# Reciprocal roots as powers on POOL, and stacks of 128 rows, in a two-block AdaLN transformer kernel

**Profiler page.** One profiled execution on the slowest core, in us unless ns is written; L12 is line 12 of the kernel. 1 busy time (PEld: TensorE's weight loads), 2 busy tenths in 40 slices (PEclk: granted clock), 3 DMA queues, 4 the chain that ended last, 5 costly groups with the idle time before them and its releaser, 6 DMA issues. The chain is left out here.

```text
span 4682.1 us, 82305 instructions
## 1 busy us (share of the span) xinstructions
PE 3766.3 (80%) x20833; PEld 2213.4 (47%) x20833; DVE 2934.0 (63%) x8376; ACT 2448.2 (52%) x7044; POOL 834.8 (18%) x968
## 2 busy tenths in 40 slices
PE   4788888888878878888787888888788887887876
PEld 3444444445444444444454454454444444444543
DVE  3666666565665666666656666666666666666665
ACT  2545546455554645546455464555545555464553
POOL 0212212021120211202112021211202112021120
PEclk9889989898898989989899898988989989898987
DMA  2010000101001010000100001000010100001001
GB/s 72 1 44 5 23 25 2 45 4 33 15 5 42 4 43 5 22 24 4 44 5 22 26 2 44 5 23 25 2 45 4 44 5 22 24 4 44 3 14 32
DMA packets 120031, 100.15 MB, mean 21 GB/s; under 512 B 13730, under 2 KB 109324, under 8 KB 119436
## 3 DMA queue, kind: packets, MB, share of 16 engines
q1 hardware_dynamic: 119532, 94.26, 7.0%
HBM read 51.50 MB, written 41.94 MB: 20 GB/s over the span
## 5 line engine op out<-in xcount | busy, mean ns | idle before, releaser
L1048 ACT ACTIVATE probs<-banks,negmax 128x128 f32<-128x128 f32 (+1 forms) x1536 | 626.0, 428 | 334.3 <-DVE negmax L1237 333.0
L1062 ACT ACTIVATE probsT<-banks 128x384 f32<-128x384 f32 (+1 forms) x1056 | 506.5, 526 | 438.3 <-PE banks L856 237.3
L754 POOL TENSOR_TENSOR probsT<-rz,one_col 128x256 f32<-128x256 f32 x384 | 233.8, 614 | 1902.6 <-DVE rz L1243 1902.6
L1236 DVE TENSOR_REDUCE negmax<-banks 128x1 f32<-128x128 f32 x768 | 218.7, 285 | 501.1 <-PE banks L844 496.6
L856 PE MATMUL banks<-ident,probs 128*128 128x128 f32 x2304 | 366.6, 295 | 167.7 <-DVE qk_sin L1247 115.3
L717 POOL TENSOR_TENSOR qk_cos<-qk_cos,qk_sin 128x512 f32<-128x512 f32 x256 | 324.9, 1269 | 933.3 <-DVE qk_sin L1344 933.3
L892 PE MATMUL banks<-wqkv_b,shifted 128*128 128x512 f32 x768 | 409.8, 650 | 64.8 <-DVE shifted L1325 61.8
L1213 DVE TENSOR_REDUCE neg_c<-banks 128x2 f32<-128x512 f32 x512 | 339.1, 684 | 110.1 <-PE banks L792 103.3
L856 PEld LDWEIGHTS banks<-ident,probs 128*128 128x128 f32 x2304 | 267.1, 148 | 279.9 <-issue 177.3
L844 PE MATMUL banks<-kT,qT 64*128 64x128 f32 (+1 forms) x3072 | 380.8, 369 | 0.0
L869 PE MATMUL banks<-probsT,v_ab 128*64 128x256 f32 (+1 forms) x3072 | 360.0, 358 | 0.0
(11 more groups left out here) (172 smaller groups left out, 7075.3 us busy)
## 6 DMA issues: line engine op xcount, KB each, us to landing
bounce<-probs SPq DMA_DIRECT2D x192, 192.0 KB, 2.8
k_heads<-bounce SPq DMA_DIRECT2D x128, 288.0 KB
x_in<-in_x SPq DMA_DIRECT2D x32, 128.0 KB, 2.1
out_x<-x_out SPq DMA_DIRECT2D x32, 128.0 KB, 1.9
wqkv_b<-in_wqkv_b SPq DMA_DIRECT2D x1, 1536.0 KB
k_heads<-in_c_rows SPq DMA_DIRECT2D x32, 48.0 KB
k_heads<-neg_rows SPq DMA_DIRECT2D x64, 12.0 KB
wqkv_a<-in_wqkv_a SPq DMA_DIRECT2D x1, 768.0 KB
```

The source lines that it names most:

```text
L754: g.tensor_tensor(spread_rz(L).rearrange("p t (a d) -> p t a d", d=DH), both, one_col[:].unsqueeze(2).unsqueeze(3).broadcast_to([P, NT, 2, ...
L1048: last = f(pair_probs[L][:, b, cols], ps(L, f"S{p}.{a}")[:, cols], ACT.Exp, bias=negmax[L][:, b, t:t + 1], accum_out=z[L][:, b, t:t + 1])
L1062: f(dst, src, func).then_inc(sem_taken(L, name), 1)
L1236: v.tensor_reduce(negmax[L][:, b, 0:1], both[:, a, 0:P], AX_X, ALU.max, negate=True)
```

**Starting point.**

| | before |
|---|---|
| time, median of 3 | 4683.96 us |
| profiled execution: its time, its span | 4683.94 us, 4682.1 us |
| PE busy | 3766.3 us (80%), 20833 matmuls |
| DVE busy | 2934.0 us (63%) |
| ACT busy | 2448.2 us (52%) |
| POOL busy | 834.8 us (18%), 968 instructions |
| mean granted TensorE clock | 0.89 |

**Computes.**

```python
h = _layernorm(x, axis=-1) * (1 + ca) + sa
x = x + ga * _L0_attn_ref(h, ...)            # stage A: causal attention, 8 heads of 64
h = _layernorm(x, axis=-1) * (1 + cb) + sb
x = x + gb * _L0_ffn_ref(h, ...)             # stage B: two layers, below
...
h = _layernorm(x, axis=-1) * (1 + ca) + sa
x = x + ga * _L1_attn_ref(h, ...)            # stage C: attention, 16 heads of 8
h = _layernorm(x, axis=-1) * (1 + cb) + sb
x = x + gb * _L1_ffn_ref(h, ...)             # stage D: gated layer with FP4 rounding
...
def l2norm(t):
    return t / jnp.clip(jnp.linalg.norm(t, axis=-1, keepdims=True), 1e-12)
def _layer(x, wqkv, qs, ksc, wo, lg, lb, w1, b1, w2, b2):
    ...
    q = l2norm(q) * qs
    k = l2norm(k) * ksc
    q, k = rotary_xpos(q, k)
    o = local_attention(q, k, v)
    x = x + o @ wo
    h = shift_token(x)
    h = (h - mu) / jnp.sqrt(var + 1e-05) * lg + lb
    ...
```

**Change tried.** POOL computes `(var + eps) ^ -0.5` in two operations and `ss ^ -0.5` in one; the ACT and DVE operations for them are gone. Stage C's stacks have their 72 rows of data first, then the 3 rows, then 53 rows of zeros, and its two score matmuls contract all 128 rows. The constant rows, now 56 instead of 3, are loaded in a step of their own (`C.rows`), after the second layer of B has left the tile. The interleaving of the two lanes is searched anew: every table in `TURNS` differs, and `SPREAD` goes from 0.8 to 0.9.

```diff
-CSTACK = CROWS + 9 * CDH
+C_DATA = 9 * CDH
+CSTACK = C_DATA + CROWS
...
-SPREAD = 0.8
+SPREAD = 0.9
...
 # sync
+            elif phase == "C.rows":
+                sp.wait_ge(*is_taken(L, i, "B1.y"))
+                sp.dma_start(k_heads[L][C_DATA:P].rearrange("p a n -> p (a n)"), a["c_rows"]).then_inc(s_stack[0][L], 16)
             elif phase == "C.stack":
                 sp.wait_ge(s_ksplit[L], 5 * i + 1)
                 n, = args
-                if n == 0:
-                    sp.wait_ge(s_ksplit[L], 5 * i + 1)
-                    sp.dma_start(k_heads[L][0:CROWS].rearrange("p a n -> p (a n)"), a["c_rows"]).then_inc(
-                        s_stack[0][L], 16)
...
 # gpsimd (POOL)
+            elif phase == "rstd":
+                k, = args
+                pool.wait_ge(s_moments[L], i * N_LN + k + 1)
+                g.tensor_tensor(rstd[L][:], mean_var[L][:, :, 1], eps_col[:].broadcast_to([P, NT]), ALU.add).then_inc(
+                    s_var[L], 1)
+                pool.wait_ge(s_var[L], i * N_LN + k + 1)
+                g.tensor_tensor(rstd[L][:], rstd[L][:], minus_half[:].broadcast_to([P, NT]), ALU.pow).then_inc(
+                    s_rstd[L], 1)
+            elif phase == "rnorm":
+                l, = args
+                n = i * DEPTH + l + 1
+                ss, rn = (t[L][:].rearrange("p u h -> p (u h)") for t in (qk_ss, qk_rn))
+                pool.wait_ge(s_ssclamp[L], n)
+                g.tensor_tensor(rn, ss, minus_half[:].broadcast_to([P, 4 * HEADS]), ALU.pow).then_inc(s_rnorm[L], 1)
...
 # tensor
-            q, k = stacks[L][0:CSTACK, 0], stacks[L][0:CSTACK, 1]
+            q, k = stacks[L][:, 0], stacks[L][:, 1]
...
 # scalar (ACT)
-            if phase == "rstd":
-
-                k, = args
-                act.wait_ge(s_moments[L], i * N_LN + k + 1)
-                f(rstd[L][:, 0, :], mean_var[L][:, :, 1], ACT.Ln, bias=eps_col[:]).then_inc(s_logvar[L], 1)
-                act.wait_ge(s_logvar[L], i * N_LN + k + 1)
-                f(rstd[L][:, 0, :], rstd[L][:, 0, :], ACT.Exp, scale=-0.5).then_inc(s_rstd[L], 1)
...
-            elif phase == "rnorm":
-
-                l, = args
-                act.wait_ge(s_ssclamp[L], i * DEPTH + l + 1)
-                f(qk_rn[L][:], qk_ss[L][:], ACT.Ln, scale=SS_SCALE).then_inc(s_logss[L], 1)
-                act.wait_ge(s_logss[L], i * DEPTH + l + 1)
-                f(qk_rn[L][:], qk_rn[L][:], ACT.Exp, scale=-0.5, bias=ss_bias[:]).then_inc(s_rnorm0[L], 1)
...
 # vector (DVE)
-            elif phase == "newton":
+            elif phase == "normed":
 
                 k, = args
-                n = 3 * (i * N_LN + k)
-                y, step = rstd[L][:, 0, :], rstd[L][:, 1, :]
-                dve.wait_ge(s_moments[L], i * N_LN + k + 1)
                 dve.wait_ge(s_rstd[L], i * N_LN + k + 1)
-                v.scalar_tensor_tensor(step, mean_var[L][:, :, 1], 1e-5, y, ALU.add, ALU.mult).then_inc(s_newton[L], 1)
-                dve.wait_ge(s_newton[L], n + 1)
-                v.scalar_tensor_tensor(step, step, -0.5, y, ALU.mult, ALU.mult).then_inc(s_newton[L], 1)
-                dve.wait_ge(s_newton[L], n + 2)
-                v.scalar_tensor_tensor(step, step, 1.5, y, ALU.add, ALU.mult).then_inc(s_newton[L], 1)
-                dve.wait_ge(s_newton[L], n + 3)
                 for t in range(NT):
                     last = v.tensor_scalar(normed[L][:, t, :], ps(L, f"tok{k}")[:, t * P:(t + 1) * P],
-                                           mean_var[L][:, t, 0:1], step[:, t:t + 1], ALU.subtract, ALU.mult)
+                                           mean_var[L][:, t, 0:1], rstd[L][:, t:t + 1], ALU.subtract, ALU.mult)
...
-                    v.tensor_scalar(qk_ss[L][:], qk_ss[L][:], 1e-24, None, ALU.max).then_inc(s_ssclamp[L], 1)
-            elif phase == "rnorm":
...
+                    ss = qk_ss[L][:].rearrange("p u h -> p (u h)")
+                    v.scalar_tensor_tensor(ss, ss, 1e-24, ss, ALU.max, ALU.max).then_inc(s_ssclamp[L], 1)
...
 # constants
-    ones = np.full((CROWS, CHEADS * T // 2), 0x3F803F80, np.uint32).view(f)
-    c["c_rows"] = np.concatenate([np.zeros_like(ones), ones], 1)
+    rows = np.zeros((P - C_DATA, 2, CHEADS * T // 2), np.uint32)
+    rows[:CROWS, 1] = 0x3F803F80
+    c["c_rows"] = rows.view(f).reshape(P - C_DATA, CHEADS * T)
```

More of the change, by code:

```diff
@@ L45 @@
 EXP_LN_SET = 6
-SS_SCALE = 2.0 ** 17
 def pair_steps():
@@ L151, in norm_phases @@
 def norm_phases(k):
-    return [("tok", k), ("stats", k), ("rstd", k), ("newton", k), ("feat", k), ("norm_out", k)]
+    return [("tok", k), ("stats", k), ("rstd", k), ("normed", k), ("feat", k), ("norm_out", k)]
 def out_phases(tag):
@@ L170 @@
 BEFORE_B1 = out_phases("B0") + geglu_phases(0) + rotary_phases(1)
-BEFORE_C = (out_phases("B1") + geglu_phases(1) + [("x_of_B",)] + norm_phases(4)
+BEFORE_C = (out_phases("B1") + geglu_phases(1) + [("x_of_B",), ("C.rows",)] + norm_phases(4)
             + [("C.qk",), ("C.v",), ("C.split",)] + [("C.stack", n) for n in range(len(C_PARTS) + CGROUPS)])
@@ L257 @@
     "sync": {
[L258 to L262, removed]
+        "start": "2 1 6 2 3 1 6 1 2 3 2 1 3 1 1 1 2 1 1 1 2 2 1 1 4 2 2 1 12 1 1 2 3 1 2 1 1 1 5 2 1 2 1 1 3 1 2 3 1",
+        "loop": "77 21 1 19 12 29 59 4 5 25 1 14 3 16 48 78",
         "end": (
[4 rows of a table removed]
[4 rows of a table added]
         ),
@@ L270 @@
     "tensor": {
-        "start": "0 1 1 1 2 1 1 4 1 2 2 1 1 3 1 3 9 3 3 1 3 1 1 2 3 2 4 1 1 1 1 1 1 1 3 2 11 1 9 1 9 1 2",
+        "start": "0 1 3 3 1 2 1 1 1 1 1 1 1 3 3 5 3 1 2 2 2 4 1 1 1 1 3 2 4 1 2 2 2 1 5 1 10 1 23",
         "loop": (
[5 rows of a table removed]
[4 rows of a table added]
         ),
         "end": (
[4 rows of a table removed]
[4 rows of a table added]
         ),
@@ L286 @@
     "scalar": {
-        "start": "2 4 1 1 2 1 1 1 1 2 1 1 2 2 1 2 1 1 6 4 4 1 3 1 1 2 3 2 3 1 4 3 5 1 4 1 8 1 9 1 5 1 2",
+        "start": "2 1 4 1 1 5 1 4 1 1 2 1 1 3 2 4 2 1 2 2 2 1 1 1 1 1 4 3 3 1 5 1 6 1 1 1 11 1 17",
         "loop": (
[4 rows of a table removed]
[3 rows of a table added]
         ),
         "end": (
[4 rows of a table removed]
[4 rows of a table added]
         ),
@@ L301 @@
     "vector": {
-        "start": "0 1 2 2 2 5 1 2 3 2 3 1 6 1 2 1 1 1 1 1 1 4 1 1 2 1 1 1 2 1 5 1 1 2 1 1 4 1 2 1 15 1 2 1 9 1 2",
+        "start": "0 1 1 1 2 2 1 1 1 2 1 1 1 2 1 5 1 1 2 2 1 2 2 1 4 1 1 2 1 1 2 1 2 1 1 1 2 2 7 1 3 1 1 1 26 1 5",
         "loop": (
[4 rows of a table removed]
[4 rows of a table added]
         ),
         "end": (
[4 rows of a table removed]
[4 rows of a table added]
         ),
@@ L316 @@
     "gpsimd": {
-        "start": "2 1 3 1 2 1 3 2 4 1 1 2 1 4 2 2 3 2 3 1 2 1 1 2 1 1 2 4 3 1 5 1 2 1 5 2 7 1 5 1 10 1 1 1 1",
+        "start": "2 2 3 2 1 1 1 4 1 1 2 1 1 2 4 1 1 1 1 1 2 3 1 2 1 3 1 1 3 2 5 1 1 4 13 1 15 1 10",
         "loop": (
-            "6 11 1 1 4 4 1 2 2 1 1 3 4 3 9 4 3 2 3 3 23 23 3 10 25 2 16 3 12 1 11 30 35 1 3 26 3 27 3 16 10 4 1 "
-            "4 2 10 1 4 3 1 4 2 5 1 3 2 3 2 3 1 2 1"
+            "4 6 3 4 3 2 2 8 7 5 7 4 2 1 2 2 1 1 2 2 4 2 3 3 3 4 7 13 11 7 48 6 2 3 4 7 1 32 7 1 2 7 35 24 3 6 3 "
+            "4 3 11 5 4 5 1 7 1 1 13 2 6 6 8 3 3 1 1 2 2 2 1 1 1 2"
         ),
         "end": (
[4 rows of a table removed]
[4 rows of a table added]
         ),
@@ L384, in build @@
     eps_col = sb("eps_col", [P, 1])
-    ss_bias = sb("ss_bias", [P, 1])
+    minus_half = sb("minus_half", [P, 1])
     x_in = per_lane("x_in", [P, NT, P])
@@ L398, in build @@
     mean_var = per_lane("mean_var", [P, NT, 2])
-    rstd = per_lane("rstd", [P, 2, NT])
+    rstd = per_lane("rstd", [P, NT])
     hT = per_lane("hT", [P, T])
@@ L462, in build @@
     s_moments = lane_sem("s_moments")
-    s_logvar = lane_sem("s_logvar")
+    s_var = lane_sem("s_var")
     s_rstd = lane_sem("s_rstd")
-    s_newton = lane_sem("s_newton")
     s_normed = lane_sem("s_normed")
@@ L478, in build @@
     s_ssclamp = lane_sem("s_ssclamp")
-    s_logss = lane_sem("s_logss")
-    s_rnorm0 = lane_sem("s_rnorm0")
-    s_rnorm_step = lane_sem("s_rnorm_step")
     s_rnorm = lane_sem("s_rnorm")
@@ L674, in phase_step @@
                 for w in range(2):
-                    sp.dma_start(stacks[L][CROWS:CSTACK, w, heads, :], bounce[L][w].rearrange(
+                    sp.dma_start(stacks[L][0:C_DATA, w, heads, :], bounce[L][w].rearrange(
                         "a b (d h) n -> (a b d) h n", h=CHEADS)[:, heads, :]).then_inc(s_stack[g][L], 16)
@@ L684, in core_step @@
                 sp.wait_ge(*is_taken(L, i, f"CN{n}"))
-                sp.dma_start(stacks[L][0:CROWS, 0, CGROUP * n:CGROUP * (n + 1), :], neg_rows[L][:, n, :]).then_inc(
+                sp.dma_start(stacks[L][C_DATA:CSTACK, 0, CGROUP * n:CGROUP * (n + 1), :], neg_rows[L][:, n, :]).then_inc(
                     s_rows[n][L], 16)
@@ L1067, in phase_step @@
         def phase_step(L, i, phase, *args):
-            if phase == "rstd":
-                k, = args
```

(25 more changed lines are left out.)

**Effect.** Change in run time: +5.3%.

The kernel after takes 4930.24 us (median of 4 runs, 4922.64 to 4937.18) against 4686.26 us for the kernel before in the same comparison: ratio 1.0526, interval [1.0498, 1.0553]. The profiled execution's span is 4934.7 us.

The account below looks back on a forecast made before the run. TensorE was taken as the busiest engine, 80% of the span, with two lanes filling its gaps. Gains of 27 us from shorter chains, 10 from DVE and 8 from fuller rows made 45 us: 4639 us, between 4570 and 4715.

Parts of the forecast that it names:

- the price of the query and key lengths: Query and key lengths: one POOL power for six small operations, about 0.7 us less in each of 64 places, 45 us.
- The warning: Norms: a POOL power of 1.5 us or more makes each about 0.8 us longer, about 4730 us; slower had 0.20.
- The norms' power: 192 norms: POOL power of 0.3 to 0.4 us, each norm about 0.4 us shorter, 77 us in all.
- a fifth to a quarter of a chain reaches the end: Norms and lengths: with TensorE idle a fifth of the time, some 27 of 122 us shorten the kernel.
- Freed DVE time: Norms: DVE gets 92 us lighter, counted as 10 us more gain.
- Fuller rows: Stage C's 128-row stacks: whether they lift a clock granted at 0.50 was left open, counted as 8 us.
- behind norm 4: Larger constant transfer: said to be issued earlier, at this place; no size given.

**Why the prediction was wrong.**

The main cause is one operation: the power over the 128x32 squared lengths of queries and keys takes 5.43 us on POOL, 64 times, and a lane needs its result before it can go on. With a multiply of the same operands in its place, which takes 0.25 us and leaves the lengths uncomputed, the kernel took 4601.5 us instead of 4930.2; the operations became 332 us shorter and the kernel 329 us. With half of the columns by power it took 4765.8 us, midway. With only this power put into the kernel before, that one took 4977.8 us instead of 4689.5.

- **The step that failed is the price of the query and key lengths.** The prediction took "by the same sizes" about 0.7 us off each of 64 places, 45 us in sum, from a 193 ns copy and a 614 ns multiply on POOL. A power isn't priced by such rows. Instead of 0.7 us shorter, each place became some 3.5 us longer: 5.43 us against 1.90 us from the ln to the rotation in one instance before. The power measured 0.70 us over 2 columns, 2.91 us over 16 and 5.43 us over 32: (5425 - 697) / 30 = 158 ns a column, and about 0.4 us besides. An add over 2 columns took 0.2 us, and one over 512 columns 1269 ns, 2.5 ns a column; the power costs some 60 times as much a column. The Trainium skill, page "GPSIMD Engine Reference", section "Elementwise — side-by-side cycle accounting", has 4497 ns for a two-input add of 2048 columns (an estimate from it: 2.2 ns a column) and nothing for a power. The trace's 2.5 ns is near that.
- **The warning was put on the wrong place.** A power of 1.5 us or more was named as the strongest way to a slower kernel, but for the norms, with 4730 us. The norms' power took 0.70 us over 2 columns: above the estimate of 0.3 to 0.4 us, yet from the first operation of the root to the normalisation a norm took 1.01 us in one instance after and 1.15 us in one before, where the prediction had 0.4 us off. The lengths have 16 times as many columns, and there the price per column decided.
- **That a fifth to a quarter of a chain reaches the end was wrong here.** It came from TensorE's idle share. But the lanes share engines that run fixed programs in order. In one place of the trace after, DVE sat 5.14 us before a rotation that needed the power, with the other lane's row maxima behind it; ACT waited 6.86 us for those, and TensorE was busy 2.28 us of 8. In sum DVE waited 257.8 us for the power. The multiply took 332 us off the operations and 329 us off the kernel; the two profiled executions differ by 300 us, of which 220 us is idle time of TensorE and 80 us its busy time for the same matmuls, with a mean granted clock of 0.926 instead of 0.895.
- **Freed DVE time was counted as 10 us of gain; none shows.** DVE and ACT lost 119 and 108 us of work. The kernel before with only the lengths' power put in took 4977.8 us; the kernel after with its stacks on 75 rows again, which adds to that the norms' powers, the new interleaving and an earlier transfer, took 4986.3 us. So beside the power these parts together made no gain. With the multiply and 75 rows the kernel took 4645.1 us against 4687.2, but there the lengths' step is 0.25 us long where the kernel before needs 1.90 us. The parts were not taken apart.
- **Fuller rows were counted as 8 us and left open.** They are worth 44 to 56 us and are the one gain that the runs show, with a granted clock that rises earlier in stage C: with 75 rows again the kernel took 4986.3 us instead of 4930.2, and with the multiply 4645.1 instead of 4601.5. In the first pair TensorE's busy time was 3802.9 us against 3740.0 us, its idle time the same within 4 us. In the runs with 75 rows the constant transfer was also 48 KB instead of 896 KB, so its cost, if any, is already in this gain. The prediction has that transfer "behind norm 4"; the program issues it ahead of that norm, and nothing here turns on it.

By runs that all compute the lengths, the loss is 288 us for their power, 9 us for the norms, the interleaving and the earlier transfer, less 56 us for the fuller rows: 241 us; measured were 244. These figures are differences from one run to the next, so that they add up is no check on them.

How the loss divides between the wait in the power's own lane and its hold on POOL's queue is settled only roughly. A power of the same length that nobody waited for, behind the rotations on POOL, cost 115 us. And an undo that put the lengths back on ACT and DVE under the new interleaving took 4829.7 us, slower than the kernel before: by its trace the ln held up ACT for 5.14 us with copies behind it that TensorE waited for. That this placing is all of the 142 us by which it was slower is not shown.

**What to carry to other kernels.**

Before a function moves to another engine, find or measure that very operation at that very width; a row of another operation on the engine doesn't price it (0.6 us for a multiply of 256 columns, 5.43 us for a power of 32). Where two streams share engines with fixed programs, look in each program for what stands behind the wait: here the other stream's ready work did, and so it hid little of the step. When one operation is moved back or forth, its place in the order moves too: changing its length in place (a cheap operation, half the columns) isolated it here, and the undo didn't. A cheap operation in place of a needed one tells what the step costs, but not whether the rest of the change is a gain.

**What the runs showed of the hardware.**

- A power on POOL takes 158 ns for each column of 128 rows, some 60 times the 2.5 ns of an add of 512 columns, and is linear from 2 to 32 columns (697, 2907, 5425 ns).
- The same bf16 matmuls, with 53 rows of zeros added, came with an earlier rise of the granted clock: mean 0.68 and 1.00 in two stretches of 8 us of stage C against 0.50 and 0.80 with 75 rows, in a program that differs in nothing else but the size of one transfer. Their shortest and longest durations were alike (270 to 272 and 421 to 422 ns), but the median of the 1024 matmuls for the row maxima was 283 ns in two runs with 128 rows and 393 to 396 ns in three with 75.
- The rotations that follow the power, one on POOL and one on DVE, start together; their medians were 1466 and 1524 ns there and 1047 and 965 ns in the run with the multiply. What else ran beside them was not varied.
- The Trainium skill, page "TensorE: Matmul & The Clock Gate", section "What's actually happening", has the clock follow how busy the array was, with two levels, 1.2 and 2.4 GHz. The trace agrees on the levels: its stretches lie between 0.50 and 1.00.
